# One TensorE loop over all sequences, and a new order and new PSUM banks on every engine

**Profiler page.** How to read it: one execution, slowest core, us unless ns; L and a number is a source line. 1 busy time by engine, 2 the same in 40 slices (tenths; PEclk the granted TensorE clock), 3 DMA queues, 4 the chain that set the end, 5 groups by cost and what they waited for, 6 DMA issues and landing times.

```text
span 2103.5 us, 76146 instructions
## 1 busy us (share of the span) xinstructions
PE 1886.2 (90%) x32736; PEld 1389.6 (66%) x32736; DVE 1465.2 (70%) x2569; ACT 1122.6 (53%) x1294; POOL 1260.1 (60%) x724
## 2 busy tenths in 40 slices
PE   6999977889999989899989999898999899999984
PEld 4787863566766667676666666676766666666673
DVE  2454447677777768687768787686878687777764
ACT  2433323455656555566556566565665556665651
POOL 0000006776867677677768677677777677777750
PEclk8999987999999999999999999999999999999996
DMA  3000001223213141222232121312121322222220
GB/s 111 1 0 0 0 1 38 56 61 92 75 40 77 40 120 48 57 60 57 60 104 64 49 69 50 120 38 67 50 69 48 109 59 58 60 58 59 58 56 21
DMA packets 70354, 118.94 MB, mean 57 GB/s; under 512 B 18384, under 2 KB 21584, under 8 KB 68560
## 3 DMA queue, kind: packets, MB, share of 16 engines
q1 hardware_dynamic: 70096, 115.20, 20.2%
HBM read 19.72 MB, written 1.05 MB: 10 GB/s over the span
## 4 chain that ended last, share of the span: by engine, by line
PE 61%; issue 11%; POOL 7%; ACT 3%; DVE 3%; POOLq 0%; ACTq 0%; DVEq 0%
PE psum L456 22%; PE psum L335 9%; PE psum L504 8%; PE psum L477 7%; PE psum L518 6%; PE psum L496 5%; POOL t L1046 4%; PE psum L524 3%; ACT v_sb L597 2%; PE psum L468 2%; POOL xs L1018 1%; POOL t L1025 1%; ACT cur L661 0%; POOL sums L1035 0%; ACT sq L587 0%
## 5 line engine op out<-in xcount | busy, mean ns | idle before, releaser
L456 PE MATMUL psum<-cur,xs 128*128 128x512 f32 x1152 | 582.4, 630 | 35.2 <-issue 11.8
L1025 POOL TENSOR_TENSOR t<-t 128x1024 f32<-128x1024 f32 x192 | 451.5, 2361 | 7.6 <-DVE t L871 7.6
L1046 POOL TENSOR_TENSOR t<-t,nrm 128x1024 f32<-128x1024 f32 x192 | 363.3, 1913 | 125.4 <-DVE shift L894 125.4
L869 DVE TENSOR_TENSOR t<-psum,rot_l 128x1024 f32<-128x1024 f32 x192 | 234.1, 1219 | 213.1 <-ACT sq L587 186.2
L587 ACT ACTIVATE sq<-psum 128x1024 f32<-128x1024 f32 x192 | 197.0, 1026 | 344.2 <-PE psum L456 344.2
L1035 POOL TENSOR_TENSOR sums<-sq 128x512 f32<-128x512 f32 x192 | 244.2, 1272 | 220.3 <-ACT sq L587 220.3
L456 PEld LDWEIGHTS psum<-cur,xs 128*128 128x128 f32 x1152 | 203.3, 196 | 210.6 <-issue 170.1
L335 PEld LDWEIGHTS psum<-ident,t 128*128 128x128 f32 x1664 | 194.3, 145 | 93.3 <-issue 91.0
L335 PE MATMUL psum<-ident,t 128*128 128x128 f32 x1664 | 216.5, 280 | 26.9 <-POOL t L1046 24.8
L1052 POOL TENSOR_TENSOR prob<-prob,rden 128x1024 f32<-128x1024 f32 x96 | 182.5, 1901 | 95.9 <-DVE rden L915 95.9
L496 PEld LDWEIGHTS psum<-pT,v 64*64 64x64 f32 x12288 | 192.4, 136 | 65.9 <-issue 65.9
(11 more groups left out here) (107 smaller groups left out, 2823.2 us busy)
## 6 DMA issues: line engine op xcount, KB each, us to landing
v<-v_sb SPq DMA_DIRECT2D x576, 128.0 KB, 2.3
v<-v_sb SPq DMA_DIRECT2D x288, 64.0 KB, 2.0
stage<-weights SPq DMA_DIRECT2D x6, 1561.5 KB
stage<-weights SPq DMA_DIRECT2D x6, 1024.0 KB
out<-x_state SPq DMA_DIRECT2D x2, 512.0 KB, 3.2
stage<-scales SPq DMA_DIRECT2D x6, 128.0 KB
cur<-wv SPq DMA_DIRECT2D x1, 512.0 KB, 4.7
cur<-wo SPq DMA_DIRECT2D x1, 512.0 KB, 4.6
```

What stands on the lines that cost most here:

```text
L456: last = nc.tensor.matmul(pair[:, c:c + BANK], xs[:, n * P:(n + 1) * P], cur[:, at + c:at + c + BANK], start=True, stop=True)
L869: nc.vector.tensor_tensor(c1, src.rearrange("p (h d) -> p h d", d=HD), own, ALU.mult)
L1025: nc.gpsimd.tensor_tensor(t1[:, t, half, :], t1[:, t, half, :], t2[:, half, :], ALU.add)\
L1046: nc.gpsimd.tensor_tensor(r, r, n, ALU.mult).then_inc(done[name], 1)
```

**Timings so far.**

- median of three runs: 2106.07 us (2104.64 to 2113.22)
- profiled execution: 2105.3 us, span 2103.5 us
- busy TensorE: 1886.2 us (90%)
- busy VectorE: 1465.2 us (70%)
- busy GpSimd: 1260.1 us (60%)
- busy ScalarE: 1122.6 us (53%)
- mean granted TensorE clock: 0.954 of full speed

**Reference program.**

```python
x = L0_attn_hidden_states                                   # (8, 256, 128)
x = _layernorm(x + _L0_attn_ref(x, Wq, Wk, Wv, Wo))
def _L0_ffn_ref(x, ...):
    for i in range(6):
        x = attn_layer(shift_tokens(x), Wqkv[i], q_scale[i], k_scale[i], Wo[i]) + x
        x = ffn_layer(shift_tokens(x), ln_g[i], ln_b[i], W1[i], b1[i], W2[i], b2[i]) + x
    return x
x = _layernorm(x + _L0_ffn_ref(x, ...))

# attn_layer: qkv = x @ Wqkv; q, k = l2norm * scale, rotated; then, for each window of 32 queries
# over 64 keys (the window before and its own), masked:
sim = jnp.einsum('bhwie,bhwje->bhwij', bq, bk2) * QK_SCALE
attn = jax.nn.softmax(jnp.where(mask, -max, sim), -1)
out = jnp.einsum('bhwij,bhwje->bhwie', attn, bv2)           # then out @ Wo
# ffn_layer: xn = layernorm(x) * g + bln; a, gate = split(xn @ W1 + b1)
#            a * gelu(gate) @ W2 + b2
```

**Change tried.** TensorE gets a loop structure of its own, `flat`: five turns of straight code, one loop over turns 5 to 47, and four turns of straight code at the end; the layer no longer appears on TensorE. Its waits for new weights are therefore no longer bound to the first turn of a layer: `q0` and `V1` wait in every turn for a count that ScalarE raises once per instance, and the waits for the output and feed-forward weights move to ScalarE, ahead of instructions that TensorE waits for already. The other engines keep `turns`. All four engines get another order within the turn, the jobs other PSUM banks, and some jobs another age; the largest age stays 4. The arithmetic of a turn is the same.

```diff
-PE_JOBS = [("M0", 2), ("Y", 3), ("M1", 2), ("V0", 6), ("PT0", 0), ("xf", 2), ("V1", 6), ("AV0", 0), ("PT1", 6),
-           ("q0", 4), ("xnT", 3), ("qT0", 0), ("k0", 2), ("kT0", 6), ("AV1", 0), ("S0", 6), ("q1", 0), ("qT1", 2),
-           ("kT1", 4), ("F1", 6), ("F2", 7), ("F0", 3), ("S1", 0), ("k1", 4)]
...
+PE_JOBS = [("F0", 0), ("S1", 2), ("M0", 7), ("Y", 6), ("M1", 7), ("PT0", 0), ("V1", 4), ("xf", 6), ("V0", 2),
+           ("AV0", 0), ("q0", 4), ("PT1", 2), ("k0", 0), ("qT0", 2), ("kT0", 6), ("AV1", 2), ("S0", 4), ("xnT", 1),
+           ("q1", 6), ("qT1", 2), ("k1", 4), ("F2", 1), ("kT1", 2), ("F1", 6)]
...
+FIRST = ("q0", "V1")
...
+def flat(eng, body):
+
+    for g in range(TURNS):
+        body(Step(g, g, None))
+    with eng.Fori(TURNS, INSTANCES) as g:
+        body(Step(g, g, None))
+    for g in range(INSTANCES, INSTANCES + TURNS - 1):
+        body(Step(g, g, None))
...
             def next_layer(layer):
-                for name in ("qk", "values", "outputs", "rotary", "ffn"):
+                for name in ("qk", "values"):
+                    sp.wait_ge(stepped[name], upto(layer * SEQS))
+                    sp.sem_inc(sp_passed, 1)
+                for name in ("outputs", "rotary", "ffn"):
                     sp.wait_ge(stepped[name], upto(layer))
                     sp.sem_inc(sp_passed, 1)
                 load_layer(layer + 1)
...
                         pe.wait_ge(done["take"], upto(i))
-                        if step.first(name):
-                            pe.wait_ge(stepped["values" if kind == "V" else "qk"], upto(step.layer))
+                        if name in FIRST:
+                            pe.wait_ge(stepped["values" if kind == "V" else "qk"], upto(i))
...
                     elif kind == "M":
                         pe.wait_ge(done[f"evO{n}"], upto(i))
-                        if step.first(name) and n == 0:
-                            pe.wait_ge(stepped["outputs"], upto(step.layer))
...
                         pe.wait_ge(done["evxn"], upto(i))
-                        if step.first(name):
-                            pe.wait_ge(stepped["ffn"], upto(step.layer))
...
-            turns(pe, turn)
+            flat(pe, turn)
...
                         nc.scalar.activation(cur[:, C_WO:C_W1], stage[:, C_WO:C_W1], ACT.Copy).then_inc(stepped["outputs"], 1)
+                        act.wait_ge(stepped["outputs"], upto(step.layer))
...
                         nc.scalar.activation(cur[:, C_V:C_WO], stage[:, C_V:C_WO], ACT.Copy).then_inc(stepped["values"], 1)
+                    elif step.on("evv0"):
+                        act.sem_inc(stepped["values"], 1)
...
                         nc.scalar.activation(cur[:, C_QK:C_V], stage[:, C_QK:C_V], ACT.Copy).then_inc(stepped["qk"], 1)
+                    elif step.on("sq0"):
+                        act.sem_inc(stepped["qk"], 1)
...
+                gelu(1)
                 value_weights()
-                values(0)
+                query_weights()
+                gelu(0)
+                exponentials(1)
                 weights(0)
                 values(1)
+                values(0)
                 output_weights()
                 outputs(0)
-                query_weights()
+                square(0, 0)
+                weights(1)
                 centred()
-                weights(1)
-                normalised()
-                square(0, 0)
+                square(0, 1)
                 queries(0)
-                square(0, 1)
                 keys(0)
                 outputs(1)
+                normalised()
                 square(1, 0)
                 queries(1)
+                exponentials(0)
+                square(1, 1)
                 keys(1)
-                exponentials(0)
-                gelu(1)
                 gelu(2)
-                gelu(0)
-                square(1, 1)
-                exponentials(1)
...
-                gated(1)
-                gated(2)
-                gated(0)
-                scores(1)
-                rotate(1, 1)
-                result()
-                square_sums(1, 1)
-                attended()
-                denominators(1)
                 layer_stats()
                 roots()
                 rotary_table()
                 rotate(0, 0)
+                rotate(0, 1)
+                square_sums(0, 1)
+                scores(0)
                 square_sums(0, 0)
-                rotate(0, 1)
-                scores(0)
-                square_sums(0, 1)
                 rotate(1, 0)
+                denominators(0)
+                rotate(1, 1)
+                gated(2)
+                gated(1)
+                gated(0)
+                scores(1)
+                result()
+                square_sums(1, 1)
                 square_sums(1, 0)
-                denominators(0)
+                attended()
+                denominators(1)
                 chain_back()
...
-                half_sums(1, 1)
+                weigh(0)
+                half_sums(1, 0)
                 add(1, 0)
                 add(1, 1)
+                take()
                 weigh(1)
-                take()
                 normalise(0, 0)
                 normalise(0, 1)
                 half_sums(0, 0)
+                half_sums(0, 1)
                 normalise(1, 0)
+                add(0, 0)
                 normalise(1, 1)
-                half_sums(0, 1)
-                add(0, 0)
-                half_sums(1, 0)
                 add(0, 1)
-                weigh(0)
+                half_sums(1, 1)
...
```

More of the change, by code:

```diff
@@ L63 @@
 L0_JOBS = [(n, job) for n, job in enumerate(L0_JOBS) if job]
-PE_JOBS = [("M0", 2), ("Y", 3), ("M1", 2), ("V0", 6), ("PT0", 0), ("xf", 2), ("V1", 6), ("AV0", 0), ("PT1", 6),
-           ("q0", 4), ("xnT", 3), ("qT0", 0), ("k0", 2), ("kT0", 6), ("AV1", 0), ("S0", 6), ("q1", 0), ("qT1", 2),
-           ("kT1", 4), ("F1", 6), ("F2", 7), ("F0", 3), ("S1", 0), ("k1", 4)]
-AGE = {"M0": 3, "Y": 4, "M1": 3, "V0": 1, "PT0": 2, "xf": 3, "V1": 1, "AV0": 2, "PT1": 2, "q0": 0, "xnT": 3,
[7 rows of a table removed]
-BANKS = {"M": 1, "Y": 1, "V": 2, "PT": 2, "xf": 1, "AV": 2, "q": 2, "xnT": 1, "qT": 2, "k": 2, "kT": 2, "S": 2, "F": 1}
-BANK_OF = dict(PE_JOBS)
[L79 to L82, removed]
+PE_JOBS = [("F0", 0), ("S1", 2), ("M0", 7), ("Y", 6), ("M1", 7), ("PT0", 0), ("V1", 4), ("xf", 6), ("V0", 2),
+           ("AV0", 0), ("q0", 4), ("PT1", 2), ("k0", 0), ("qT0", 2), ("kT0", 6), ("AV1", 2), ("S0", 4), ("xnT", 1),
+           ("q1", 6), ("qT1", 2), ("k1", 4), ("F2", 1), ("kT1", 2), ("F1", 6)]
+AGE = {"F0": 4, "S1": 2, "M0": 3, "Y": 4, "M1": 3, "PT0": 2, "V1": 1, "xf": 3, "V0": 1, "AV0": 2, "q0": 0, "PT1": 2,
[7 rows of a table added]
+BANKS = {"F": 1, "S": 2, "M": 1, "Y": 1, "PT": 2, "V": 2, "xf": 1, "AV": 2, "q": 2, "k": 2, "qT": 2, "kT": 2, "xnT": 1}
+BANK_OF = dict(PE_JOBS)
+FREED = {"F0": "st0", "S1": "ms1", "M0": "xm", "Y": "ya", "M1": "xm", "PT0": "evp0", "V1": "evv1", "xf": "xn",
+         "V0": "evv0", "AV0": "evO0", "q0": "rq0", "PT1": "evp1", "k0": "rk0", "qT0": "evq0", "kT0": "evk0",
+         "AV1": "evO1", "S0": "ms0", "xnT": "evxn", "q1": "rq1", "qT1": "evq1", "k1": "rk1", "F2": "st2",
+         "kT1": "evk1", "F1": "st1"}
+FIRST = ("q0", "V1")
 TURNS = max(AGE.values()) + 1
@@ L317, in windows @@
                                 sp.dma_start(v4[r:r + KEYS, t, w, :], v_sb[at:at + KEYS, t, c]).then_inc(v_in[t], 16)
+                windows(0)
                 windows(1)
-                windows(0)
             turns(sp, turn, next_layer)
@@ L423, in claim @@
                     for b in range(bank, bank + BANKS[name[:-1] if name[-1].isdigit() else name]):
-                        user, i = last_user(place, b)
+                        user, i = holder(place, b)
                         if user is None or user in waited or (name, user) == ("M1", "M0"):
@@ L428, in claim, with holder @@
                         pe.wait_ge(done[FREED[user]], upto(i))
-                def last_user(place, b):
+                def holder(place, b):
                     for user, bank in reversed(jobs[:place]):
```

**After the run.** Change in run time: -3.7%.

The changed kernel takes 2030.07 us (median of four, 2027.33 to 2034.17) against 2106.53 us: a ratio of 0.9633, 95% interval 0.9606 to 0.9660. It is faster by 76 us, where 126 were forecast; the time lies 10 us above the stated range.

The account below looks back on a forecast made before the run. TensorE was taken to bound the local layers, its turns lengthened by code structure. One loop was to cut 43 turns from 1542 to 1423 us, 119 us less (1987 us); 7 us for the new order gave 1980 us, range 1952 to 2020.

Parts of the forecast that it names:

- 126 were forecast: Whole kernel: 119 us from TensorE's one loop and 7 us from the new order, giving 1980 us.
- the stated range: Whole kernel: the forecast time of 1980 us was given as lying within 1952 to 2020 us.
- lose 2 to 8 us a turn where it came to other code: TensorE, local layers: turns in new or left code cost 2 to 8 us above 32.9, shown as issue.
- one first pass of 40.75 and 42 turns of 32.91 make 1423 us: TensorE's one loop: the 43 repeated turns were to take 1423 us, against 1542 before.
- the 7 us credited to the new order: Order within the turn, all engines: 7 us taken off 1987 us, giving 1980 us.
- at best half a us to gain from TensorE's wait for t: TensorE's wait for GpSimd's normalised t: 22.0 us in 42 turns, the most the new order could remove.
- The rival named in the forecast, a ring through VectorE and GpSimd: Local-layer turns: new order holds each at 37.5 us, 1612 for 43, time 2176 us; slower by over 0.5%: chance 0.04.
- the 1542 that one layer multiplied by five and three loop turns had given: Kernel before, the same 43 turns: five layers of 286.59 us and three layer 0 loop turns (109.1), 1542 us.
- 119 + 7 forecast: Whole kernel: 119 us saved by TensorE's one loop, plus 7 us by the new order.

**Why the prediction was right about the cause and wrong about the size.**

**Cause: TensorE's loop over all sequences, and it is shown.** TensorE was expected to run a turn (the 24 jobs that advance every instance by one step) in 32.9 us where its code had just run, and to lose 2 to 8 us a turn where it came to other code. With only the loop changed and the old order kept, the kernel took 2023.43 us (0.9602 of before, 0.9559 to 0.9645); with only the new order it took 2093.24 us (0.9963, 0.9940 to 0.9986); the whole change takes 2030.07 (0.9633). Idle time of TensorE in the local layers that no engine releases fell from 86 to 8 us, and with it the packets in the instruction queue from 199 to 36; with the straight code put back under the new order both came back (62 us, 199 packets).

A rule of the Trainium skill stands behind this: "Runtime: NRT & Kernel Launch", section Instruction fetch mechanics, says that TensorE's instruction buffer holds 2048 instructions and that a taken branch to code outside the window that is held forces a fetch. A turn has 643 products and as many weight loads, so an estimate from that page puts one turn inside the buffer; the trace agrees, with no issue idle in the 42 later passes of the changed kernel's loop. The Trainium skill also says there that the fetch of straight code is mostly hidden; this case's trace differs, with 0.8 to 2.7 us of issue idle in each straight turn of layers 1 to 5 of the kernel before (a layer's first left aside), and the measurement decides.

**The size: the step that failed is "one first pass of 40.75 and 42 turns of 32.91 make 1423 us"; they took 1465.0.** That sum gave all but the first of the 43 turns in TensorE's one loop the length of a loop turn of before without stalls. The 43 turns, by the starts of each turn's first output product (a layer starts in five of them):

| us | forecast | changed kernel | loop alone, old order |
|---|---|---|---|
| first pass | 40.75 | 34.6 | 39.3 |
| five layer starts | 164.6 | 190.7 | 191.0 |
| 37 other turns | 1217.7 | 1239.7 (33.51 each) | 1219.5 (32.96 each) |
| together | 1423 | 1465.0 | 1449.7 |

- *Layer starts, 26 us too little.* The sum gave a layer's first turn the price of any turn, because TensorE no longer has layers. The other engines still do. In the changed kernel such a turn took 35.4 to 40.4 us: ScalarE's 1.90 us weight copy delays a gelu and so VectorE, at four of the five VectorE stands idle for 3.0 to 3.2 us after its jump back to a layer's code, TensorE waits, and in the same four the granted clock falls, to 0.87 at the worst. With VectorE's layers written out, so that nothing jumps back, four of the five took 35.1 to 35.5 us at full clock and one 37.9 at 0.91; with the copy moved behind other work as well, all five took 33.8 us, as an ordinary turn. In the step from 190.7 us for the five to 168.9, TensorE's own busy time fell from 171.9 to 160.5: about half of the cost was slower work, at the lower clock. With the loop under the old order the starts cost as much, 191.0 us, there by TensorE's own waits for the copy (2.0 us) and for ScalarE's count (1.8 us).
- *Ordinary turns, 22 us too little, and the 7 us credited to the new order did not come in them.* The old turn of 32.91 was taken for the new order's, with at best half a us to gain from TensorE's wait for t, the queries and keys that GpSimd normalises. That wait grew instead, from 22.0 to 73.3 us. The rival named in the forecast, a ring through VectorE and GpSimd, is what happened, at 33.2 to 33.8 us a turn instead of the 37.5 that would have made the kernel slower. In this ring VectorE takes its reciprocal roots, GpSimd normalises with them, TensorE transposes and computes the scores (9.23 us outside VectorE), and VectorE works from these scores to its next roots (23.98 us): 33.21 us, a turn. A run with 0.79 us of root instructions taken out of this ring cut the turn by 0.81, and the time to 1986.18 us, with TensorE's list unchanged.
- *Other terms.* The first pass cost 6 us less than forecast. The 43 turns of before came to 1532.5 us, not the 1542 that one layer multiplied by five and three loop turns had given. In the changed kernel the loop began 11 us earlier; as it began 12 us later again in the run with the copy moved, whose order is otherwise the same, this is not put down to the order.

Together: 119 + 7 forecast, less 42 in the changed kernel's loop turns, less 9.5 in those of before, less the 7, and 11 back ahead of the loop make 78 us, and the spans of the two profiled executions differ by 2103.5 - 2025.2 = 78.3.

What stays open: whether the old turn of 32.9 us is held by a ring of its own or by TensorE was not tried, nor why ordinary turns of the changed kernel come as 33.2 and as 33.8 us. The times do not show what the order costs beside the loop, since the intervals of the loop alone and of the whole change overlap; its longer turn is seen in the traces alone. Under straight code the same order was worth 0.4%. And what decides whether the clock falls after a wait is not shown.

**What to carry to other kernels.**

This TensorE showed idle "issue" time in its unrolled turns and none in the later passes of a loop: it was paying for its code, and making the body one loop took 4% off the time. Where a trace shows the same, compare pass with pass in it to price the loop beforehand. When one engine loses its layer boundary, price the boundary on the others before giving all turns the cheapest turn's length: a weight copy and a jump on engines that were off the path came back as waits. And a turn's length under a new order is not that of the old one: walk the ring through the engine with the least slack, and change one link of it to see whether the turn follows.

**What was not expected of the hardware.**

- A jump of VectorE back to an earlier layer's code cost 3.0 to 3.2 us of idle time at the four layer starts that have one; the start without one had 0.2 us, and with the same code written out it was 0.4 us at most. The same section of "Runtime: NRT & Kernel Launch" in the Trainium skill gives most engines a smaller instruction buffer than TensorE's and says that a taken branch to code outside the window that is held forces a fetch before execution goes on; the trace agrees, as the idle time goes with the jump.
- A layer start of the changed kernel had 3.3 us of waits for t on TensorE in an otherwise full turn, and slower products after them, 3.64 instead of 2.07 us for the same 128, with 3.9 us more busy time in the turn than in an ordinary one (35.97 against 32.10 us, granted clock 0.87): what followed cost more than the wait. It does not always follow. With VectorE's layers written out, waits of 2.2 us at five layer starts were followed by a clock of 1.00 in four turns and of 0.91 in the fifth; with the roots shortened, waits of 2.6 us at two starts by 0.87 and 0.91, and waits of 2.6 and 2.7 us at two others by 1.00.
